# Masked attention: mask and bias added on GpSimd instead of a mask product on TensorE

### Which function is being tuned?

```python
scores = q @ k.T                      # per head and batch: 512 x 512
scores = scores + bias[head]          # relative-position bias, or a given 512 x 512 side bias per head
scores = where(mask[batch, key], scores, NEG)
scores = where(key <= query, scores, NEG)            # causal
scores = concatenate([null_score, scores])           # one extra "null" key
out    = softmax(scores) @ concatenate([null_v, v])
```

### What does the change do?

The masks are now held on all 128 partitions. GpSimd adds mask and bias for both heads of a tile into the place in `S` where the scores will go, two units ahead, as soon as the unit that had the buffer before has been turned. The mask products on TensorE are gone. VectorE adds the scores from PSUM to what stands in `S`, in place. The wait that lets a side bias be loaded again, the order of GpSimd's first operations and the constants change to suit.

```diff
@@ -642,7 +642,7 @@
             if side is not None:
                 for pair in range(PAIRS):
                     if pair >= 2:
-                        sp.wait_ge(negated, (pair - 1) * B * TPB * 2)
+                        sp.wait_ge(masked, (pair - 1) * B * TPB)
                     for h in range(2):
                         for qt in range(TPB):
                             n = (qt + 1) * P
...
+            def mask_bias(s):
+
+                pair, b = unit(s)
+                if s >= 2:
+                    pool.wait_ge(t_out, max(turns.place[s - 2, qt, heads[0]] for qt in range(TPB)
+                                            for heads in head_groups(qt)) + 1)
+                if side is not None:
+                    pool.wait_ge(bias_ready, 2 * pair + 2)
+                for qt in TILES:
+                    n = (qt + 1) * P
+                    plain = toeplitz[:, 2 * pair:2 * pair + 2, N - n:N] if side is None else \
+                        bias[:, pair % 2 * 2:pair % 2 * 2 + 2, qt, N - n:N]
+                    pool.tensor_tensor(S[:, s % 2, qt, :, 1:1 + n], plain,
+                                       mask[:, None, b * N:b * N + n].to_broadcast([P, 2, n]), ALU.add)\
+                        .then_inc(masked, 1)
+
...
 
             if side is not None:
                 causal(0)
-                causal(1)
+            elif mask is not None:
+                loads.wait(pool)
             if null:
                 null_column(0)
                 null_column(1)
+            if mask is not None:
+                mask_bias(0)
+                mask_bias(1)
+            if side is not None:
+                causal(1)
             for s in range(UNITS):
                 spread_inverse(s)
                 if null:
                     null_weight(s)
                     if s + 2 < UNITS:
                         null_column(s + 2)
+                if mask is not None and s + 2 < UNITS:
+                    mask_bias(s + 2)
                 if side is not None and s % B == B - 1 and s // B + 2 < PAIRS:
                     causal(s // B + 2)
...
                 n = (qt + 1) * P
                 if i >= 2:
                     pe.wait_ge(negated, 2 * (i - 1))
-                if mask is not None:
-                    for h in range(2):
-                        pe.matmul(psS[:, i % 2 * 2 + h, 0:n], C.sel[rows(pair, h), :],
-                                  mask[rows(pair, h), b * N:b * N + n], start=True, stop=False, skip_group_check=True)
                 for h in range(2):
                     r = rows(pair, h)
                     keys = kT[r, b * N:b * N + n] if len(kT.shape) == 2 else kT[r, group(pair), b * N:b * N + n]
                     pe.matmul(psS[:, i % 2 * 2 + h, 0:n], qT[r, group(pair), b * N + qt * P:b * N + (qt + 1) * P],
-                              keys, start=mask is None, stop=True, skip_group_check=True,
+                              keys, start=True, stop=True, skip_group_check=True,
                               tile_position=(r.start, 0)).then_inc(s_out, 1)
 
...
                 s, qt = step(i)
                 pair, b = unit(s)
                 n, head = (qt + 1) * P, 2 * pair + h
-                if side is not None:
-                    dve.wait_ge(bias_ready, head + 1)
+                if mask is not None:
+                    dve.wait_ge(masked, i + 1)
                 dve.wait_ge(s_out, 2 * i + h + 1)
-                add = toeplitz[:, head, N - n:N] if side is None else bias[:, pair % 2 * 2 + h, qt, N - n:N]
+                add = toeplitz[:, head, N - n:N] if mask is None else S[:, s % 2, qt, h, 1:1 + n]
                 dve.tensor_tensor_reduce(out=S[:, s % 2, qt, h, 1:1 + n], in0=psS[:, i % 2 * 2 + h, 0:n], in1=add,
                                          scale=-1.0, scalar=nnull[:, b * TPB + qt, head:head + 1] if null else BIG,
                                          op0=ALU.add, op1=ALU.min, accum_out=nmax[:, s % 2, qt, h:h + 1])\
...
                 for n, (m, _) in enumerate(masks):
-                    for p in (0, DH):
-                        sp.dma_start(raw[p:p + 1, n, :], dram_view(I[m], 0, [[TOK, 1], [1, TOK]]))\
-                            .then_inc(loaded, 16)
+                    sp.dma_start(raw[:, n, :], dram_view(I[m], 0, [[0, P], [1, TOK]])).then_inc(loaded, 16)
 
             @block.gpsimd
             def _(pool):
                 for m, v in ((self.ident, 0.0), (self.identb, 0.0), (self.trib, 0.0), (self.ones, 1.0),
-                             (self.upto, 1.0), (self.sel, 0.0), (self.mask_bf1, 0.0), (self.mask_bk0, 0.0)):
+                             (self.upto, 1.0)):
                     pool.memset(m[:, :], v).then_inc(cleared, 1)
                 pool.iota(desci[:, :], pattern=[[-1, E]], base=E, channel_multiplier=0).then_inc(cleared, 1)
                 pool.iota(filleri[:, :], pattern=[[1, N]], base=1, channel_multiplier=3).then_inc(cleared, 1)
-                pool.wait_ge(cleared, 10)
+                pool.wait_ge(cleared, 7)
 
                 pool.affine_select(out=self.upto[:, :], in_=self.upto[:, :], compare_op=ALU.is_ge, fill=0.0,
                                    base=0, pattern=[[1, P]], channel_multiplier=-1)
...
             @block.vector
             def _(dve):
 
-                dve.wait_ge(cleared, 10)
-                for p in (0, DH):
-                    dve.memset(self.sel[p:p + 1, :], 1.0)
+                dve.wait_ge(cleared, 7)
                 dve.tensor_copy(self.desc[:, :], desci[:, :])
                 dve.tensor_copy(self.filler[:, :], filleri[:, :])
-                dve.wait_ge(loaded, 64)
+                dve.wait_ge(loaded, 32)
                 for n, (_, m) in enumerate(masks):
-                    for p in (0, DH):
-                        dve.tensor_scalar(m[p:p + 1, :], raw[p:p + 1, n, :], 1.0, -NEG, ALU.subtract, ALU.mult)
+                    dve.tensor_scalar(m[:, :], raw[:, n, :], 1.0, -NEG, ALU.subtract, ALU.mult)
```

More of the change, by code:

```diff
@@ L618, in attend @@
                                 "spread_in", "pv_out", "o_in", "bias_ready"))
-        weighed = st.sem("weighed")
+        weighed, masked = st.sem("weighed"), st.sem("masked")
         bias_in = [st.sem(f"bias_in{n}") for n in range(4)]
@@ L3024, in __init__ @@
         self.mask_bk0 = sb("mask_bk0", [P, TOK], BF16)
-        self.sel = sb("sel", [P, P], BF16)
         self.filler = sb("filler", [P, N], BF16)
```

### Where does the old version spend its time?

How to read it: one execution, slowest core, us unless ns; L and a number is a source line. 1 busy time by engine, 2 the same in 40 slices (tenths; PEclk the granted TensorE clock), 3 DMA queues, 4 the chain that set the end, 5 groups by cost and what they waited for, 6 DMA issues and landing times. The chain is left out here.

```text
span 2355.1 us, 34787 instructions
## 1 busy us (share of the span) xinstructions
PE 1994.6 (85%) x11332; PEld 1091.7 (46%) x11332; DVE 1272.3 (54%) x3459; ACT 984.7 (42%) x2474; POOL 312.0 (13%) x484
## 2 busy tenths in 40 slices
PE   3799889969999766998588879978878786999698
PEld 2455545545563333555345534435445353555343
DVE  4677547636755463774656444354434435776243
ACT  1466246616633312663124423334434343565133
POOL 0010010001103200110020020024224130000000
PEclk8899979989999987999798889989999998899799
DMA  1620020012300002220000012100000006000121
GB/s 46 183 63 2 5 73 1 1 61 66 97 6 1 21 3 65 68 68 7 23 19 2 4 54 72 36 7 11 6 15 1 16 10 155 27 1 1 38 69 48
DMA packets 86000, 85.30 MB, mean 36 GB/s; under 512 B 23542, under 2 KB 62875, under 8 KB 85851
## 3 DMA queue, kind: packets, MB, share of 16 engines
q1 hardware_dynamic: 85850, 83.45, 12.4%
HBM read 82.71 MB, written 16.42 MB: 42 GB/s over the span
## 5 line engine op out<-in xcount | busy, mean ns | idle before, releaser
L117 ACT ACT_TABLE_LOAD x40 | 51.3, 1283 | 239.9 <-PEq L90 239.8
L781 ACT ACTIVATE l1b_at_S<-l1b_at_S,l1b_at_nmax 128x513 f32<-128x513 f32 (+3 forms) x128 | 71.1, 556 | 59.2 <-DVE l1b_at_nmax L825 46.7
L781 ACT ACTIVATE l0b_at_S<-l0b_at_S,l0b_at_nmax 128x513 f32<-128x513 f32 (+3 forms) x128 | 71.1, 556 | 57.2 <-DVE l0b_at_nmax L825 45.8
L825 DVE CUSTOM_DVE_ANT_0 l1b_at_S<-l1b_at_psS,l1b_at_bias,l1b_nnull 128x512 f32<-128x512 f32 (+3 forms) x128 | 65.1, 546 | 47.2 <-PE l1b_at_psS L715 37.9
L781 ACT ACTIVATE l3b_at_S<-l3b_at_S,l3b_at_nmax 128x513 f32<-128x513 f32 (+3 forms) x128 | 71.1, 557 | 45.7 <-DVE l3b_at_nmax L825 45.5
L781 ACT ACTIVATE l0c_at_S<-l0c_at_S,l0c_at_nmax 128x513 f32<-128x513 f32 (+3 forms) x128 | 71.1, 556 | 45.7 <-DVE l0c_at_nmax L825 45.6
L825 DVE CUSTOM_DVE_ANT_0 l0b_at_S<-l0b_at_psS,l0b_at_bias,l0b_nnull 128x512 f32<-128x512 f32 (+3 forms) x128 | 65.1, 546 | 45.8 <-PE l0b_at_psS L715 37.1
L781 ACT ACTIVATE l0a_at_S<-l0a_at_S,l0a_at_nmax 128x512 f32<-128x512 f32 (+3 forms) x128 | 71.0, 555 | 44.0 <-DVE l0a_at_nmax L825 44.0
L2217 DVE TENSOR_TENSOR l3f_x_hid<-l3f_x_a,l3f_x_cb 128x512 f32<-128x512 f32 x64 | 44.3, 693 | 78.2 <-ACT l3f_x_a L2198 77.1
L2217 DVE TENSOR_TENSOR l2f_x_hid<-l2f_x_a,l2f_x_cb 128x512 f32<-128x512 f32 x64 | 44.3, 693 | 77.9 <-ACT l2f_x_a L2198 76.6
L825 DVE CUSTOM_DVE_ANT_0 l0c_at_S<-l0c_at_psS,l0c_T,l0c_nnull 128x512 f32<-128x512 f32 (+3 forms) x128 | 65.0, 547 | 36.7 <-PE l0c_at_psS L715 36.7
(11 more groups left out here) (1129 smaller groups left out, 4853.9 us busy)
## 6 DMA issues: line engine op xcount, KB each, us to landing
bias_copies_l0c<-bias_table_l0c SPq DMA_DIRECT2D x1, 5112.0 KB, 25.5
bias_copies_l0a<-bias_table_l0a SPq DMA_DIRECT2D x1, 5112.0 KB, 26.6
bias_copies_l3b<-bias_table_l3b SPq DMA_DIRECT2D x1, 5112.0 KB, 26.5
l0c_T<-bias_copies_l0c SPq DMA_DIRECT2D x4, 1024.0 KB, 8.9
l0a_T<-bias_copies_l0a SPq DMA_DIRECT2D x4, 1024.0 KB, 8.6
l0b_at_bias<-in_fside_16xSxS SPq DMA_DIRECT2D x16, 256.0 KB, 3.6
l1b_at_bias<-in_fside_16xSxS SPq DMA_DIRECT2D x16, 256.0 KB, 3.7
l2f_x_w<-in_L_ffn_W SPq DMA_DIRECT2D x16, 256.0 KB, 3.0
```

Source lines behind the costliest of these rows:

```text
L117: act.activation(st.sb(f"table_{func.name}{n}", [P, 1])[:, :], x, func, scale=0.0)
L781: act.activation(x, x, ACT.Exp, bias=nmax[:, s % 2, qt, h:h + 1], scale=-1.0, accum_out=rsum[:, s % 2, qt, h:h + 1]).then_inc(probs, 1)
L825: dve.tensor_tensor_reduce(out=S[:, s % 2, qt, h, 1:1 + n], in0=psS[:, i % 2 * 2 + h, 0:n], in1=add, scale=-1.0, scalar=nnull[:, b * TPB + ...
```

### How long did it take before?

| | before |
|---|---|
| measured, median of 3 (us) | 2352.22 |
| the profiled execution's own time / its span (us) | 2357.28 / 2355.1 |
| TensorE busy | 1994.6 us, 85% |
| VectorE busy | 1272.3 us, 54% |
| ScalarE busy | 984.7 us, 42% |
| GpSimd busy | 312.0 us, 13% |
| granted TensorE clock, mean | 0.92 |

### What happened to the run time?

Change in run time: -0.39%.

The kernel after takes 2346.73 us (median of 20 runs, 2336.03 to 2351.32). The kernel before, run as often beside it, takes 2355.05 us. The ratio is 0.9961, 95% interval 0.995 to 0.9973: faster by 0.4%, or 8.3 us between the medians, where 26 us were forecast. 2346.73 us lies inside the stated range and within 1% of the time before, an outcome to which the forecast gave 0.26.

What follows compares the result with a forecast made beforehand. The prediction took TensorE to set the pace in the four masked attentions. From 2352 us it took 29 us for the mask products (80% of 36) and added 3 us for stage starts: 2326 us, range 2305 to 2362.

Steps and rivals of the forecast that it cites:

- the time between a mask pair and the scores behind it: Masked attentions, TensorE: removing mask products saves 0.57 us a unit, 9 us a stage, 36 us in four.
- VectorE's work at its size: Masked attentions: VectorE's own work does not change in size, it only reads another buffer.
- The 20% taken off for VectorE: Only 80% of 36 us counted, 29 us: VectorE's small tile, ending 0.28 us before the 384-key scores, will begin delaying them.
- TensorE hardly waits: Masked attentions: TensorE is busy 137.8 of 139.4 us in one, 140.7 of 147.4 in another, so savings shorten the path.
- the way it might have lost: GpSimd additions at 3.2 ns an element need 9.3 to 10 us a unit and bound it, about 2375 us; no separate chance.
- the forecast 5.2 to 6.5: GpSimd's added mask work per unit, in us: 2,560 elements per partition at 2.0 to 2.5 ns each.
- The 3 us forecast for the four starts: Each masked stage's first tile waits some 2.4 us for its mask, mostly hidden or won back; 3 us added for all four.
- the forecast's reason: At stage starts, the null column coming before the second causal fill helps hide or win back the 2.4 us mask wait.

### Why was the prediction wrong?

**The main cause: on TensorE a mask product cost about a third of its own stream.** A unit is a pair of heads of one batch, four tiles of 512, 128, 384 and 256 keys; a score group is the two mask products and the two score products of one tile. The forecast took the time between a mask pair and the scores behind it, 0.17 us at 384 keys and 0.57 us over a unit, for what the pair costs, and let all of it come off TensorE's path. That step failed. The offset is right (0.22 us at 512 keys, 0.17 at 384, 0.12 at 256, 0.07 at 128), but scores that open their own group take longer than scores behind a pair: at 512 keys 1.06 us against 0.96, over a unit 2.97 against 2.60. So 0.37 of the 0.58 us came back in the scores, and 0.21 was left. Leaving the products out of the kernel before, with nothing put on GpSimd, took the unit of the plain attentions (those with a relative bias) from 9.00 to 8.79 us and that of the attentions with the side bias from 9.11 to 8.90: 0.21 us each, the same as the start times of the groups give. Issuing them twice shows the other half: the second pair had nothing left to hide, and the 512-key group grew by its whole stream, 0.21 us. What the first pair hides is about 0.10 us a group at 256 keys and more, and 0.06 at 128, where the pair itself takes only 0.07. It looks like the load of the scores' weights, which runs while the mask streams and stands open without it; no run here took that load apart from other costs of a group's first product.

The Trainium skill ("TensorE: Matmul & The Clock Gate", section "LDWEIGHTS (loading the stationary operand)") gives P / 1.2 ns for a load of P columns, whatever the number of rows, which makes an estimate of 107 ns for 128. The 0.10 us a group lies near it, but the profile's own records of these f32 loads say 188 ns on average, so the figure does not settle that it is the load.

**A second wait on VectorE gave back half of the rest in two of the four attentions.** The forecast kept VectorE's work at its size, and its sums did keep it (547 ns on average before and after in one plain attention). But each sum now waits for the mask as well as for the scores, and where VectorE is idle it starts 0.21 us after TensorE's next group in place of 0.10. The trace shows what stands in between: on VectorE's sequencer (DVEq) the wait for the scores has become a semaphore instruction of its own, 21 ns long, eight in a unit, and a sum of an idle VectorE starts 0.106 us after it. These are the waits of one unit in a plain attention after the change, and of one unit in an attention with the side bias before it; before the change the plain attentions have none.

```profile
L843 DVEq EVENT_SEMAPHORE  x8: 21/21/21, 185.3 to 191.3; - x8
...
L823 DVEq EVENT_SEMAPHORE  x8: 21/21/21, 980.0 to 986.0; - x8
```

The delay does not stay off the path: the sums of the 384-key tile stand ahead of the copy that frees a bank of PSUM for the turned inverse (the spread inverse sums, which TensorE turns as it turns the scores), and TensorE waits for that copy. With the second wait moved to a place where VectorE is not idle, the unit fell from 8.90 to 8.79 us in all four attentions, and the kernel took 2344.26 us beside 2359.32 for the kernel before on the same chip. The attentions with the side bias had two waits already, so they kept their whole 0.21 us and the plain ones only 0.10. Whether it is enough to write the two waits in the other order, so that the one for the long finished mask sum stands alone, was not tried.

The Trainium skill ("Perfetto Trace Analysis", section "Identifying Dependency Chains") says that an instruction which waits for several engines may get semaphore instructions of its own put in ahead of it. The trace agrees, with the eight instructions above and the 0.106 us from one of them to the sum of an idle VectorE.

**The 20% taken off for VectorE was put in the wrong place.** The forecast feared that VectorE's 128-key sums would hold back the scores of 384 keys. They could not: the scores of a tile wait for the sums two tiles before, for 384 keys those of the 512-key tile, and before the change these ended 1.75 us ahead (180.27 + 0.75 against 182.77). The scores of 384 keys start as the values before them end. What VectorE held back was the turned inverse, and it did so before the change as well: with every mask product issued twice the units are longer, and 0.11 us of waiting there went. So the forecast's "TensorE hardly waits" left out a wait that stood in every unit.

**GpSimd was sized rightly, and the way it might have lost did not come.** The additions take 5.6 us a unit, within the forecast 5.2 to 6.5, far from the 3.2 ns an element at which GpSimd would have set the pace. With the wait moved, units with GpSimd's additions last 8.79 us, and units of the kernel before without products and without additions last the same. The 3 us forecast for the four starts did not show. VectorE's first sum does come later after the first score product, by 0.8 and 0.9 us in the plain attentions (2.11 to 2.95 and 2.02 to 2.92) and by 3.7 and 3.5 us in those with the side bias (7.42 to 11.15 and 7.79 to 11.33). But counted to the third unit the plain ones lost only 0.5 and 1.8 us, and those with the side bias gained 0.3 and 2.3 us, because their first unit is shorter (12.3 to 8.4 and 13.8 to 8.1 us). That fits the forecast's reason, the null column filled before the second causal fill, but no run took it apart. Together the starts cost nothing, or about 1 us if the first two units are credited with the saving of the steady ones. They stand in one profile of each kernel, and the first unit of the two plain attentions after the change lasts 7.0 and 8.4 us, so they are known to about a microsecond.

**The sum, mended.** A steady unit gained 0.10 us in two attentions and 0.21 in the two others. With 13 such units each, that is 8 us, and the measured difference of the medians is 8.3 us. That they agree so closely is partly luck: in the two profiles the four attentions are 9.6 us shorter together (1.6, 2.9, 5.0 and 0.1), and the fifth, which the change leaves alone, is 3.6 us longer, with a lower granted clock (below).

### What carries over to other kernels?

Price a product by the start of the group behind it with and without the product, not by its own stream: a small product ahead of a larger one may only fill time that the larger one would otherwise need to get going (0.10 us a group here). A second semaphore in front of an instruction that another engine already waits for cost 0.11 us here; if the semaphore was passed long ago, put its wait where the engine is busy. And follow an engine with idle time through the buffers that it frees: VectorE was busy three quarters of the time and still set when TensorE could go on.

### What did the runs show of the hardware?

- GpSimd's f32 additions from SBUF to SBUF and VectorE's sums ran side by side without slowing each other: 547 ns a sum before and after, and 2,119 ns for the first addition of 1,024 elements in `l0c`, with VectorE idle, against 2,134 ns on average. The sums read one operand from PSUM and one from SBUF.
- TensorE's granted clock took back part of the gain in a stage that the change does not touch. The fifth attention, `l0a`, from VectorE's first scores to its last, before:

```profile
324.20:463.80 139.60, 137.78 (x846) 72.81 (x846) 99.06 (x343) 94.58 (x299) 9.20 (x15) 0.94 0.00 1
```

and after:

```profile
319.20:463.50 144.30, 142.51 (x846) 74.67 (x846) 99.29 (x345) 94.68 (x299) 9.19 (x15) 0.91 0.00 1
```

Its steady units are the same in all five profiles (8.60 and 8.74 us in turn), but its third unit lasts 11.8 us after and 8.6 before: TensorE stays longer at 1.2 GHz early in the stage. From 320 to 332, to 338 and to 355 us the granted clock is 0.78, 0.50 and 0.83 before, and 0.52, 0.50 and 0.71 after, where 0.50 is 1.2 GHz; from 332 us on TensorE is busy throughout in both. The stretch takes 4.7 us more (the attention 3.6, from the first write of its queries to their last use). The long third unit stands in the three profiles without mask products on TensorE (11.6 to 11.8 us) and in neither of the two with them. Whether the products themselves or only the time at which the stage starts makes the difference was not tried.
